# Second normalised rows halved on GpSimd ahead of its bookkeeping, and the choice of experts on VectorE divided over two places of the step

## The edit

The high half moves from ScalarE to GpSimd, where both halves are now made directly after each other, behind `root2` and ahead of `book`. The wait of `root2` on the high half of the group before goes. VectorE's work on the gate's scores is cut in two: `choose` stays in its place up to the indices of the largest, and `classify`, which sorts the pair, makes its code and the membership, comes at the end of the same step.

```diff
--- before.py
+++ after.py
@@ -33,16 +33,17 @@
 ORDER = (("rows_x", 0), ("output", 3), ("sums0", 1), ("qkv0", 0), ("probs1", 2),
          ("rows_h0", 1), ("scores0", 0), ("gate", 4), ("ranks", 5), ("sums1", 2), ("qkv1", 1), ("rows_h1", 2),
          ("probs0", 0), ("scores1", 1))
-PAIRED = ("gate", "ranks", "root2", "norm2", "high2", "low2", "slots", "book", "scatter")
+PAIRED = ("gate", "class", "ranks", "root2", "norm2", "halves2", "slots", "book", "scatter")
 LAST = 6
 
 
 ACT_ORDER = (("rows_x", 0), ("scores1", 2), ("qkv0", 0), ("probs1", 2), ("rows_h0", 1), ("norm2", 3), ("scores0", 0),
-             ("ranks", 5), ("qkv1", 1), ("rows_h1", 2), ("high2", 3), ("probs0", 0))
+             ("ranks", 5), ("qkv1", 1), ("rows_h1", 2), ("probs0", 0))
 DVE_ORDER = (("qkv1", 2), ("rows_h1", 3), ("probs0", 1), ("scores1", 2), ("rows_x", 0), ("output", 3),
-             ("sums0", 1), ("qkv0", 0), ("probs1", 2), ("slots", 6), ("gate", 4), ("scores0", 0), ("rows_h0", 1), ("sums1", 2))
-POOL_ORDER = (("rows_x", -1), ("root2", 3), ("book", 5), ("low2", 3), ("scatter", 6))
-SP_ORDER = (("rows_x", -3), ("low2", 3))
+             ("sums0", 1), ("qkv0", 0), ("probs1", 2), ("slots", 6), ("gate", 4), ("scores0", 0), ("rows_h0", 1), ("sums1", 2),
+             ("class", 4))
+POOL_ORDER = (("rows_x", -1), ("root2", 3), ("halves2", 3), ("book", 5), ("scatter", 6))
+SP_ORDER = (("rows_x", -3), ("halves2", 3))
 
 BANK = {"rows_x": "V", "rows_h0": "Q", "rows_h1": "X", "q0": "Q", "k0": "X", "q1": "O", "k1": "Q", "v0": "V",
         "v1": "V", "output": "X", "sums0": "O", "sums1": "V", "scores0": "S", "scores1": "S", "probs0": "T",
@@ -433,7 +434,7 @@
                                                pay[j % PAYS][:, b, 0:D].bitcast(F16)).then_inc(x2T_in[j % 2], 16)
 
                 next_adjacency(2, 2)
-                steps(SP_ORDER, {"rows_x": next_adjacency, "low2": turn_normalised})
+                steps(SP_ORDER, {"rows_x": next_adjacency, "halves2": turn_normalised})
 
                 for b in range(G):
                     sp.wait_ge(scattered[b], 16 * GROUPS)
@@ -590,17 +591,17 @@
                     then_norm(nc.gpsimd.tensor_tensor(ve[:, :], ve[:, :], rt[:, :], ALU.mult))
                     then_norm(nc.gpsimd.tensor_tensor(ve[:, :], ve[:, :], rt[:, :], ALU.mult))
                     then_norm(nc.gpsimd.tensor_scalar(ve[:, :], ve[:, :], -0.5, 1.5, ALU.mult, ALU.add))
-                    if j >= 1:
-                        pool.wait_ge(hi2_set, j)
                     then_norm(nc.gpsimd.tensor_tensor(root[:, :], rt[:, :], ve[:, :], ALU.mult))
                     then_norm(nc.gpsimd.tensor_tensor(shift2[:, :], m[:, :, 0], root[:, :], ALU.mult))
                     nc.gpsimd.tensor_scalar(shift2[:, :], shift2[:, :], -1.0, None, ALU.mult).then_inc(root_set, 1)
                     nc.gpsimd.iota(pay[k][:, :, TOKEN:TOKEN + 1], pattern=[[T, G], [1, 1]], base=j * G * T,
                                    channel_multiplier=1)
 
-                def low_normalised(u, r):
+                def halve_normalised(u, r):
                     j = u // 2
                     k = j % PAYS
+                    pool.wait_ge(xn2_set, j + 1)
+                    nc.gpsimd.tensor_copy(pay_part(k, 0), xn2[:, :, :]).then_inc(hi2_set, 1)
                     pool.wait_ge(hi2_set, j + 1)
                     nc.gpsimd.tensor_tensor(pay_part(k, 1), xn2[:, :, :], pay_part(k, 0),
                                             ALU.subtract).then_inc(lo2_set, 1)
@@ -658,7 +659,7 @@
 
                 rows_x(0, 0)
                 steps(POOL_ORDER, {"rows_x": lambda u, r: u and rows_x(u, r), "root2": root_again,
-                                   "low2": low_normalised, "book": book, "scatter": scatter},
+                                   "halves2": halve_normalised, "book": book, "scatter": scatter},
                       {1: layer_1_weights, 2: lambda: (constants(), split_bout()), 4: low_gate, 5: split_b2,
                        **{6 + part: lambda part=part: low_ffn(part) for part in range(4)}})
 
@@ -768,11 +769,6 @@
                         last = nc.scalar.activation(xn2[:, b, :], pay_x(j % PAYS, b), ACT.Identity,
                                                     bias=shift2[:, b:b + 1], scale=root[:, b:b + 1])
                     last.then_inc(xn2_set, 1)
-
-                def high_normalised(u, r):
-                    j = u // 2
-                    act.wait_ge(xn2_set, j + 1)
-                    nc.scalar.activation(pay_part(j % PAYS, 0), xn2[:, :, :], ACT.Copy).then_inc(hi2_set, 1)
 
                 def ranks_out(u, r):
                     j = u // 2
@@ -793,7 +789,6 @@
                     "probs1": lambda u, r: probs_hi(1, u, r),
                     "rows_h1": lambda u, r: rows_hi(h1T[r], bv[1], "rows_h1", u),
                     "norm2": normalise_again,
-                    "high2": high_normalised,
                     "ranks": ranks_out,
                 }, {
                     **{pieces + 1: lambda: layer_norm_root(act, 2)},
@@ -942,13 +937,12 @@
 
                 TOP_STEPS = 4
 
+                def then_top(j, step, ins):
+                    ins.then_inc(top_step, 1)
+                    dve.wait_ge(top_step, TOP_STEPS * j + step)
+
                 def choose(u, r):
                     j = u // 2
-
-                    def then_wait(step, ins):
-                        ins.then_inc(top_step, 1)
-                        dve.wait_ge(top_step, TOP_STEPS * j + step)
-
                     dve.wait_ge(fill[BANK["gate"]], n("gate", u) + 1)
                     nc.vector.tensor_tensor(gs[:, :, :], bank_of("gate")[:, 0:G * E].rearrange("p (b e) -> p b e", e=E),
                                             bg_bc[:, :].unsqueeze(1).broadcast_to([P, G, E]),
@@ -957,15 +951,19 @@
                     hold(nc.vector, held_v)
                     for b in range(G):
                         last = nc.vector.max(top[:, b, :], gs[:, b, :])
-                    then_wait(1, last)
+                    then_top(j, 1, last)
                     hold(nc.vector, held_v)
                     for b in range(G):
                         last = nc.vector.max_index(topi[:, b, :], top[:, b, :], gs[:, b, :])
-                    then_wait(2, last)
-                    then_wait(3, nc.vector.tensor_copy(topf[:, :, :], topi[:, :, 0:2]))
+                    last.then_inc(top_step, 1)
+
+                def classify(u, r):
+                    j = u // 2
+                    dve.wait_ge(top_step, TOP_STEPS * j + 2)
+                    then_top(j, 3, nc.vector.tensor_copy(topf[:, :, :], topi[:, :, 0:2]))
                     both = ab[j % 2]
                     nc.vector.tensor_tensor(both[:, :, 0], topf[:, :, 0], topf[:, :, 1], ALU.min)
-                    then_wait(4, nc.vector.tensor_tensor(both[:, :, 1], topf[:, :, 0], topf[:, :, 1], ALU.max))
+                    then_top(j, 4, nc.vector.tensor_tensor(both[:, :, 1], topf[:, :, 0], topf[:, :, 1], ALU.max))
                     nc.vector.scalar_tensor_tensor(out=code[j % 2][:, :], in0=both[:, :, 0], scalar=float(E),
                                                    in1=both[:, :, 1], op0=ALU.mult, op1=ALU.add).then_inc(code_set, 1)
                     dve.wait_ge(code_set, j + 1)
@@ -1002,6 +1000,7 @@
                     "rows_h1": lambda u, r: rows_lo(h1T[r], bv[1], "rows_h1", u),
                     "output": residual,
                     "gate": choose,
+                    "class": classify,
                     "slots": slots_of,
                 }, {
                     **{k + 1: lambda k=k: before_step(k) for k in range(pieces + 2)},
```

## The program it belongs to

```python
x = x + gnn(layernorm(x), adj)      # x: 64 graphs x 128 nodes x 128 features
x = x + ffn(layernorm(x))

def gnn(x, adj):                    # two layers of masked attention, 4 heads
    h0 = graph_mha(x, adj > 0, Wq0, bq0, Wk0, bk0, Wv0, bv0)
    x1 = concatenate((x, h0)); h1 = graph_mha(x1, adj > 0, Wq1, bq1, Wk1, bk1, Wv1, bv1)
    return relu(concatenate((x1, h1)) @ Wout + bout)

def ffn(x):                         # 8 experts, each token goes to 2 of them, unweighted
    _, idx = top_k(x @ Wg + bg, 2)
    mask = one_hot(idx, 8).sum(-2)
    h = gelu(einsum('td,edh->teh', x, W1) + b1)
    y = einsum('teh,ehd->ted', h, W2) + b2
    return einsum('ted,te->td', y, mask)
```

## Baseline

| | before |
|---|---|
| time, median of 3 runs | 841.42 us (840.2 to 843.09) |
| the profiled execution, its own time | 841.12 us |
| its span in the profile | 839.4 us |
| busy: TensorE (PE) / VectorE (DVE) / ScalarE (ACT) / GpSimd (POOL) | 565.1 / 544.4 / 463.0 / 429.2 us |
| pipeline over the units, about 85 to 635 us: PE / DVE / ACT / POOL busy | 366.0 / 352.5 / 300.6 / 283.1 us |
| granted TensorE clock in that stretch | 0.80 of full speed |

### Its profile

The page is one execution under the profiler, slowest core; times in us unless marked ns, Lnnn a source line. Parts: engine busy times, 40 slices in busy tenths (PEclk is TensorE's granted clock), DMA queues, the critical chain, the costliest instruction groups (busy, mean ns, idle before and its releaser), DMA issues. The chain is left out here.

```text
span 839.4 us, 22739 instructions
## 1 busy us (share of the span) xinstructions
PE 565.1 (67%) x8303; PEld 467.7 (56%) x8303; DVE 544.4 (65%) x1571; ACT 463.0 (55%) x1413; POOL 429.2 (51%) x867
## 2 busy tenths in 40 slices
PE   2898668595776859586675859586310588888883
PEld 1676556474564637465464647364210577777782
DVE  5798677685675767585675767575411377777772
ACT  4678557483655747374654738374310466666661
POOL 4325474844637263553727264452555256656663
PEclk9799788796978879696978879696755799999997
DMA  8888010101011010101101010101101344455430
GB/s 228 254 264 277 18 32 24 54 2 53 18 38 47 7 54 2 52 6 49 27 28 49 6 53 2 40 8 34 41 1 52 90 105 108 112 113 110 96 78 1
DMA packets 95438, 55.21 MB, mean 66 GB/s; under 512 B 49226, under 2 KB 91629, under 8 KB 95330
## 3 DMA queue, kind: packets, MB, share of 16 engines
q1 hardware_dynamic: 77138, 27.76, 14.8%
q0 software_dynamic: 5984, 13.13, 5.1%
q10 hardware_dynamic: 12208, 12.87, 4.6%
HBM read 17.78 MB, written 27.55 MB: 54 GB/s over the span
## 5 line engine op out<-in xcount | busy, mean ns | idle before, releaser
L749 ACT ACTIVATE pr<-bS,nmax 128x128 f32<-128x128 f32 x512 | 138.5, 379 | 167.9 <-DVE nmax L898 167.9
L669 POOL DMA_INDIRECT out<-ysum,rows x91 | 100.0, 1098 | 77.5 <-DVE ysum L1033 55.1
L588 POOL TENSOR_SCALAR ve<-mv 128x4 f32<-128x4 f32 x16 | 3.7, 233 | 178.5 <-DVE mv L939 178.5
L898 DVE TENSOR_REDUCE nmax<-bS 128x4 f32<-128x512 f32 x128 | 82.2, 683 | 11.5 <-PE bS L1109 11.3
L347 PE MATMUL bX<-wg_hi,x2T 128*128 128x8 f16 x128 | 7.7, 170 | 112.6 <-DMA x2T<-pay 109.4
L1138 PE MATMUL bT<-ident,pr 128*128 128x128 f32 x512 | 80.2, 307 | 4.3 <-ACT pr L749 4.2
L656 POOL DMA_INDIRECT slots<-pay,slot x64 | 64.4, 1007 | 19.7 <-issue 16.9
L1138 PEld LDWEIGHTS bT<-ident,pr 128*128 128x128 f32 x512 | 67.9, 161 | 6.2 <-ACT pr L749 6.0
L1020 DVE CAST staged<-staged 128x512 f16<-128x512 f32 x91 | 43.2, 475 | 43.1 <-ACT staged L815 39.2
L347 PEld LDWEIGHTS bX<-wg_hi,x2T 128*128 128x128 f16 x128 | 6.3, 104 | 115.4 <-DMA x2T<-pay 112.0
L953 DVE TENSOR_TENSOR gs<-bX,bg_bc 128x32 f32<-128x32 f32 x16 | 3.1, 192 | 97.2 <-PE bX L347 97.2
(11 more groups left out here) (245 smaller groups left out, 2201.4 us busy)
## 6 DMA issues: line engine op xcount, KB each, us to landing
slots<-blank ACTq DMA_DIRECT2D x5, 1496.0 KB, 6.4
rows<-slots SPq DMA_DIRECT2D x22, 264.0 KB
slots<-blank ACTq DMA_DIRECT2D x3, 1632.0 KB, 10.9
adj<-in_adj SPq DMA_DIRECT2D x32, 128.0 KB, 2.1
xs<-in_x SPq DMA_DIRECT2D x7, 512.0 KB, 7.5
staged<-slots SPq DMA_TRANSPOSE x91
out<-ysum,rows POOLq DMA_INDIRECT x91, 2.4
staged<-in_L_ffn_W SPq DMA_DIRECT2D x1, 1024.0 KB
```

The source lines that it names most:

```text
L669: nc.gpsimd.indirect_dma_start(flat, bass.IndirectOffsetOnAxis(rows[i // SET % SETS][:, i % SET, D:D + 1].bitcast(U32), 0), ysum[k][:, :], ...
L749: last = nc.scalar.activation(pr[l][r][:, j, a, :], bS[j][:, a * T:(a + 1) * T], ACT.Exp, bias=nmax[l][r][:, j, a:a + 1])
L898: nc.vector.tensor_reduce(nmax[l][r][:, j, :], bS[j][:, :].rearrange("p (a k) -> p a k", k=T), axis=AX.X, op=ALU.max, negate=True).then_in ...
```

## Timing with the edit

Run time went down by 14.0%.

The kernel after takes 723.35 us (median, 722.74 to 723.56) against 840.81 us before, a ratio of 0.8601 with a 95% interval of 0.8578 to 0.8625. Its profiled span is 721.1 us, against 839.4 us.

A forecast was written before the change was run, and what follows sets the result against it. Bound by a wait, not an engine's load: about 105 us of wait, 10 to 15 for sorting and 15 to 30 for clock, less 25 to 40 for new waits, given as about 112 us gained; 729 us, range 705 to 765.

The forecast's parts named there:

- What bounds the kernel: Ahead of the gate matmuls, TensorE's wait for the transposed rows, 6.3 to 7.5 us at some 15 gates, goes: about 105 us.
- The chain to the landing: From normalised rows to gate: GpSimd makes both halves by about 292.2, transposes land near 299.2 instead of 307.7, bookkeeping hardly later.
- The sorting: On VectorE behind the gate: moving it takes 1.27 us from ahead of the maxima, worth 10 to 15 us.
- The clock: In the 12.3 us behind the gate, granted 0.57: a better clock regains 1 to 2 us, 15 to 30 us in all.
- New waits: On GpSimd, about 27 us of chained work per pair, and VectorE, about 24 us: they take back 25 to 40 us.

## Afterwards

### Why the prediction was right

The change gains 118 us because the rows of the gate now land before TensorE's turn. The main cause is the place of the two halves in GpSimd's order: with the same instructions on the same engines, but the halves behind the bookkeeping, the kernel takes 828.4 us instead of 723.4 us, and TensorE is idle ahead of the gates for 125.9 us instead of 15.5 us. With the halves moved alone, and the sorting left in its old place, the kernel takes 744.5 us, 97 us less than before.

- **What bounds the kernel.** The forecast took the stage to be bound by a wait and not by an engine's load. That held. Before the change TensorE stood idle 112.6 us ahead of the gates; now 15.5 us are left, of which 13.15 us lie ahead of the very last gate, where no other unit is left to fill the time. The forecast gave 105 us for this, as 6.3 to 7.5 us at 15 gates; the idle time fell by 97 us. The mean misled it: the waits of the middle gates were 5.4 to 6.6 us, and the last two were 9.45 and 20.71 us, of which 2.39 and 13.15 us stay. The mean also took in 3.2 us ahead of the first gate, which comes no earlier now; so 94 us of the wait were gained between the first gate and the last.
- **The chain to the landing.** It was to be ready about 9 us earlier, with the bookkeeping hardly delayed. The transposes start 1.95 us behind the normalisation instead of 10.96 us, and the bookkeeping waits only 0.23 us for the ranks, where it had waited 3.71 us. The cast was bounded by the subtraction's 1.16 us and took 0.61 us. By the Trainium skill (GPSIMD Engine Reference, section "Engine selection") an elementwise operation with one input runs at roughly line rate on GpSimd and one with two inputs about half as fast as on VectorE; the trace agrees in so far as the cast takes half as long as the subtraction of the same 512 columns.
- **The engine does not matter.** With the cast on ScalarE, directly behind the normalisation, the kernel takes 724.0 us, the same.
- **The sorting, undersized.** Its 1.27 us ahead of the maxima were priced at 10 to 15 us. Alone it gave 22.5 us (819.4 us), and on top of the early halves 21 us (744.5 to 723.4). 1.27 us in 15 pairs are 19 us already, so the discount was wrong: the sorting went into 1.04 us in which VectorE had stood idle for `q1T`, takes 0.94 us, and costs next to nothing there.
- **The clock, oversized.** The stretch behind the gate was to regain 1 to 2 us in each pair of steps. Low clock there costs more than that: with unread matmuls in both waits of the step TensorE was granted 1.00, and a pair took 35.1 us, against 37.6 us with only the first wait filled. But the change gives back little of it. The early halves alone shorten a pair by 6.8 us, of which 6.3 us are the wait, and the granted clock in the 12.3 us behind the gate is 0.72, up from 0.57; of the 0.5 us left, 0.3 us fit the sorting, which took 1.04 us there instead of 1.36 us. The moved sorting then takes off another 1.7 us on average. It does so in two steps: every second pair is 1.1 us shorter, still with 0.72 behind the gate, and the pairs between are 2.3 us shorter, with 0.86 there. So the clock gives back 1.1 us in every second pair and little more, under 1 us in a mean pair. The forecast laid the low clock to the wait for the rows; the runs show that a second wait behind it, of 3.25 us for VectorE's half of `h0T`, brings the clock down by itself. Moving the sorting cuts that wait to 2.15 us, and there the eight transposes take 1.15 us in the shorter pairs and still 1.91 us in the longer ones, against 1.04 us at the high clock. The Trainium skill (TensorE: Matmul & The Clock Gate, Part 1) says that the throttled state is the default and that activity releases it; the run with both waits filled agrees, with 1.00 behind the gate.
- **New waits, which did not come.** 25 to 40 us were taken off for waits on GpSimd and VectorE, as GpSimd was thought to have 27 us of chained work in a pair. In a pair of 28.5 us the chain takes 24.7 us (335.14 to 359.80), with 1.9 us of waits in it, and GpSimd is then still idle 3.81 us for the next statistics. Only the end gave something back, 3.1 us: there GpSimd is busy with the scatter until 520.85 us when the last codes are ready at 517.12 us, and so does its last bookkeeping from the ranks on 3.4 us later behind the last gate than before, when it had idled 4.38 us for those codes.

The forecast, 729 us and a gain of 112 us, thus lies near the measured 723.35 us partly by luck, because errors cancel. Its own terms, each at its middle, make 107.5 us and not 112: 105 for the wait, 12.5 for the sorting and 22.5 for the clock, less 32.5 for new waits. The 122 us that were gained from the first gate to the last are 94 us of wait, 19 us of sorting (1.27 us in 15 pairs) and 9 us left for the clock and all else; the division of the last 28 us is an estimate. So the wait was set 11 us and the clock some 13 us too high, the sorting some 6 us too low, and the deduction for new waits nearly 30 us too high.

### What to carry to other kernels

Where an engine waits on a transfer, follow the transfer back through every in-order queue that it passes. If its source is ready long before it is issued, moving the issuing work ahead of unrelated work on that queue can be worth the whole wait, while the engine that does it may matter nothing. Look also for idle time on the queue that receives the moved work: here two operations of 1.8 us together cost nothing, as they fill a wait for another result, and the sorting likewise. To price a stretch at the low clock, fill every idle gap ahead of it: here one gap left open, of 3.50 us, brought the low clock back.

### What the runs showed of the hardware

- Keeping TensorE busy through the 6.4 us of the first wait held the granted clock at 1.00 (2.4 GHz) there, but behind an idle stretch of 3.50 us the same step fell to the lower level again (1.2 GHz; eight transposes in 1.91 us instead of 1.04 us).
- The length of one idle stretch did not settle it: in the kernel after, the step behind every gate from 177 us to 450 us has the same wait of 2.14 to 2.16 us, and the eight transposes behind it take 1.91 us in every second pair of steps (29.6 us, clock 0.88) and mostly about 1.15 us in the others (28.5 us, clock 0.94). The timelines of two gates in succession:

```profile
354.86 0.39 PE L1079 MATMUL bO<-h0T,wa_hi 128*128 128x256 f16 x1 [2.15 <-DVE h0T L874]
358.03 1.15 PE L1137 MATMUL bT<-ident,pr 128*128 128x128 f32 x8
...
383.34 0.39 PE L1079 MATMUL bO<-h0T,wa_hi 128*128 128x256 f16 x1 [2.16 <-DVE h0T L874]
386.51 1.91 PE L1137 MATMUL bT<-ident,pr 128*128 128x128 f32 x8
```
- The five operations of the sorting on VectorE, the same in every kernel, took mostly 1.36 us in the kernel before, 1.04 us in the same place with the halves early, and 0.94 us at the end of the step. Why they differ was not tested.
